# A vision block on one core: batch 0 gets an order of its own, the last value product is split around the first queries and keys, four output tiles are converted in batch 1

**Profiler page.** How to read it: one execution, slowest core, us unless ns; L and a number is a source line. 1 busy time by engine, 2 the same in 40 slices (tenths; PEclk the granted TensorE clock), 3 DMA queues, 4 the chain that set the end, 5 groups by cost and what they waited for, 6 DMA issues and landing times.

```text
span 999.3 us, 18971 instructions
## 1 busy us (share of the span) xinstructions
PE 888.6 (89%) x6976; PEld 455.8 (46%) x6976; DVE 736.6 (74%) x1398; ACT 494.4 (49%) x1053; POOL 478.9 (48%) x531
## 2 busy tenths in 40 slices
PE   1628999999989969999999999999999999999565
PEld 0225555555544425444544544454454445444321
DVE  7998887986521476677787687787777877877845
ACT  6863434756521565455455455555454554554510
POOL 3253233656542335355464554554654554645521
PEclk9778999999999979999999999999999999999788
DMA  8925576566556678978878978889798788888641
GB/s 337 382 75 146 172 201 173 176 201 168 181 171 189 144 165 160 182 133 176 174 129 163 169 147 160 164 147 166 149 155 163 134 172 175 135 168 162 130 80 53
DMA packets 370459, 165.50 MB, mean 166 GB/s; under 512 B 324160, under 2 KB 352576, under 8 KB 370368
## 3 DMA queue, kind: packets, MB, share of 16 engines
q1 hardware_dynamic: 370368, 164.30, 73.6%
HBM read 50.87 MB, written 33.69 MB: 85 GB/s over the span
## 4 chain that ended last, share of the span: by engine, by line
PE 49%; DVE 9%; DMA 5%; POOL 3%; ACT 2%; issue 2%; SPq 1%; DVEq 0%; ACTq 0%
PE pj L264 41%; PE pj L1444 4%; DMA xs<-x_dram 2%; PE sc L1423 2%; DVE negmax L1155 2%; DVE sc L1153 2%; ACT pr L1321 1%; PE ops L1433 1%; POOL psp L1024 1%; PE ops L1435 1%; DMA wt<-psp 1%; PE ops L1434 1%; DMA ot<-osp 1%; POOL hb L1019 1%; DVE hb L1183 1%
## 5 line engine op out<-in xcount | busy, mean ns | idle before, releaser
L264 PE MATMUL pj<-wt,xt 128*128 128x512 f16 x1488 | 336.6, 383 | 8.0 <-DMA xt<-xs 4.6
L1024 POOL TENSOR_TENSOR psp<-pr,psp 128x512 f16<-128x512 f32 x128 | 153.1, 1196 | 202.7 <-ACT psp L1326 202.7
L1321 ACT ACTIVATE pr<-sc,negmax 128x128 f32<-128x128 f32 x512 | 145.8, 368 | 200.6 <-DVE negmax L1157 200.3
L264 PEld LDWEIGHTS pj<-wt,xt 128*128 128x128 f16 x1488 | 142.7, 98 | 177.8 <-issue 10.0
L264 PE MATMUL pj<-wt,ot 128*128 128x512 f16 x816 | 188.4, 385 | 9.8 <-DMA ot<-osp 8.9
L264 PE MATMUL pj<-wt,xs 128*128 128x512 f16 x768 | 174.5, 381 | 1.6 <-DMA xs<-x_dram 1.6
L1024 POOL TENSOR_TENSOR qs<-qr,qs 128x512 f16<-128x512 f32 x64 | 86.4, 1350 | 93.8 <-ACT qs L1314 78.0
L264 PEld LDWEIGHTS pj<-wt,ot 128*128 128x128 f16 x816 | 77.8, 99 | 101.9 <-issue 10.9
L264 PEld LDWEIGHTS pj<-wt,xs 128*128 128x128 f16 x768 | 72.7, 98 | 85.5 <-issue 4.2
L1133 DVE SCALAR_TENSOR_TENSOR qr<-pj,coef,sinp 128x256 f32<-128x256 f32 x64 | 30.7, 480 | 90.4 <-ACT sinp L1302 47.6
L1155 DVE TENSOR_REDUCE negmax<-sc 128x4 f32<-128x512 f32 x128 | 88.5, 691 | 4.4
(11 more groups left out here) (161 smaller groups left out, 1334.7 us busy)
## 6 DMA issues: line engine op xcount, KB each, us to landing
kl<-k_dram SPq DMA_DIRECT2D x23, 512.0 KB, 3.3
k_dram<-kst SPq DMA_DIRECT2D x32, 256.0 KB, 3.4
x_dram<-xs SPq DMA_DIRECT2D x15, 512.0 KB, 3.6
vh_dram<-vh SPq DMA_DIRECT2D x16, 264.0 KB, 3.6
vh<-vh_dram SPq DMA_DIRECT2D x32, 132.0 KB, 2.6
wt<-in_L_attn_wv SPq DMA_DIRECT2D x8, 512.0 KB, 7.2
wt<-in_L_attn_wk SPq DMA_DIRECT2D x8, 512.0 KB, 15.7
wt<-in_L_attn_wq SPq DMA_DIRECT2D x8, 512.0 KB, 10.2
```

Source lines behind the costliest of these rows:

```text
L264: last = pe.matmul(pj[:, bank], a(k), wt[:, m, k, hf, part], start=(k, n) == (0, 0), stop=(k, n) == (NA - 1, 2))
L1024: pool.tensor_tensor(out_, full, high, ALU.subtract).then_inc(done, 1)
L1321: last = act.activation(pr[:, g % 2, j], sc[:, w % 4, j], ACT.Exp, bias=negmax[:, w, j:j + 1])
```

**Old kernel.**

| | before |
|---|---|
| median of 3 runs | 1001.19 us (1000.62 to 1001.2) |
| the profiled execution's own time | 1001.14 us |
| its span | 999.3 us |
| mean granted clock of TensorE | 0.961 |
| TensorE (PE) busy | 888.6 us, 89% |
| VectorE (DVE) busy | 736.6 us, 74% |
| ScalarE (ACT) busy | 494.4 us, 49% |
| GpSimd (POOL) busy | 478.9 us, 48% |

**Task.**

```python
h = _L0_tok_ref(L0_tok_log_dt, x, L0_tok_B, ...)          # K = 2 * Re(sum over n of C' * exp(dtA * l)), l < 1024
n = _layernorm(h)
q, k, v = rotary(n @ wq.T), rotary(n @ wk.T), n @ wv.T
p = softmax(where(causal, q @ k.T * hd ** -0.5, -1e30))   # per head
h = h + (p @ v) @ wo.T
m = _layernorm(h)
iscale = max(abs(m), axis=1) / 127
i8 = clip(round(m / iscale), -127, 127)
h = h + (i8 @ qweight_t) * iscale * wscale + bias
```

**Change tried.**

- The value product of the last chunk writes to the two banks of ops instead of pj. Its second half is multiplied after the first queries and keys.
- Batch 0 leaves the common loop on all five engines and gets a list of its own, in which softmax waves of batch 0 stand between the products of batches 0 and 1 and their rotations.
- In it the SyncE queue turns the rows of batch 2 (normed_turned(2)) after the second queries of batch 1, and loads the output weights in other places.
- The last four of the eight output weight tiles are converted (out_highs, out_lows) in waves 0 to 3 of batch 1; the load of wscale and bias moves from wave 2 to wave 5 there.

The diff, cut; where the loop now starts at 1, conditions on i are simplified in it.

```diff
         NEXT_LAST, LAST_ROWS = NCH - 2, NCH - 1
 
+        def values_bank(n, hf):
+
+            return ops[:, hf].rearrange("p k t -> p (k t)") if n == LAST_ROWS else pj[:, hf]
+
         def load_rows(sp, n, rows_):
 
...
@@ -272,7 +276,7 @@
                 pe.wait_ge(tile_low, NA)
                 pe.wait_ge(scale_rdy, 2)
             need(pe, v_low, 2 * (n - 1) + hf + 1)
-            product(pe, V, hf, hf, lambda k: turned[:, 0, k], lambda k: turned[:, 1, k], v_full)
+            product(pe, V, hf, values_bank(n, hf), lambda k: turned[:, 0, k], lambda k: turned[:, 1, k], v_full)
 
         xs_rows = xs[:].rearrange("p r n -> p (r n)")
...
@@ -941,34 +945,50 @@
             turn_rows(sp, LAST_ROWS, xt[:], last_halves)
             store_rows(sp, LAST_ROWS, last_halves)
             normed_turned(0)
+            store_values(sp, NEXT_LAST)
             for n, words in enumerate(w8_words):
                 sp.dma_start(words, w8.rearrange("(k p) n -> p k n", p=P)[:, 4 * n:4 * n + 4]).then_inc(w8_in, 16)
-            store_values(sp, NEXT_LAST)
             load_out(W_OUT[0:2])
+            queries_turned(0, 0)
+            keys_turned(0, 0)
             store_values(sp, LAST_ROWS)
-            queries_turned(0, 0)
+            normed_turned(1)
             for hf in range(2):
                 load_values(0, hf)
-            keys_turned(0, 0)
-            normed_turned(1)
+            load_out(W_OUT[2:4])
+            for w in range(2):
+                probabilities_turned(0, w)
             queries_turned(0, 1)
-            load_out(W_OUT[2:4])
-
-            for i in range(LAST):
+            for w in range(2, 4):
+                probabilities_turned(0, w)
+            keys_turned(0, 1)
+            queries_turned(1, 0)
+            load_out(W_OUT[4:5])
+            for w in range(4, 6):
+                probabilities_turned(0, w)
+            keys_turned(1, 0)
+            load_out(W_OUT[5:6])
+            for w in range(6, WAVES):
+                probabilities_turned(0, w)
+            queries_turned(1, 1)
+            load_out(W_OUT[6:8])
+            load_values(1, 0)
+            normed_turned(2)
+            outputs_turned(0, 0)
+            load_residual(0)
+
+            for i in range(1, LAST):
                 for w in range(WAVES):
                     if w == 0:
                         keys_turned(i, 1)
                     probabilities_turned(i, w)
-                    if i == 0 and w < 4:
-                        load_out(W_OUT[4 + w:5 + w])
                     if w == 1:
                         if i >= 2:
                             quantised_turned(i - 2)
                         queries_turned(i + 1, 0)
                     if w == 2:
-                        if i:
-                            outputs_turned(i - 1, 1)
-                            load_values(i, 1)
+                        outputs_turned(i - 1, 1)
+                        load_values(i, 1)
                         keys_turned(i + 1, 0)
                     if w == 3:
                         queries_turned(i + 1, 1)
...
@@ -1050,9 +1070,22 @@
             weights8(range(4, 6))
             keys_low(0, 0)
             weights8(range(6, NA))
+            for w in range(2):
+                probabilities_low(0, w)
             queries_low(0, 1)
-
-            for i in range(LAST):
+            for w in range(2, 4):
+                probabilities_low(0, w)
+            keys_low(0, 1)
+            queries_low(1, 0)
+            for w in range(4, 6):
+                probabilities_low(0, w)
+            keys_low(1, 0)
+            for w in range(6, WAVES):
+                probabilities_low(0, w)
+            queries_low(1, 1)
+            outputs_low(0, 0)
+
+            for i in range(1, LAST):
                 for w in range(WAVES):
...
@@ -1208,31 +1241,46 @@
             values_low(dve, NCH - 3, 1)
             for hf in range(2):
                 values_low(dve, NEXT_LAST, hf)
-            for hf in range(2):
-                values_low(dve, LAST_ROWS, hf)
+            values_low(dve, LAST_ROWS, 0)
             queries_rotated(0, 0)
             keys_rotated(0, 0)
+            values_low(dve, LAST_ROWS, 1)
+            for w in range(3):
+                maxima(0, w)
             queries_rotated(0, 1)
-
-            for i in range(LAST):
+            maxima(0, 3)
+            keys_rotated(0, 1)
+            out_lows(W_OUT[0:1])
+            queries_rotated(1, 0)
+            out_lows(W_OUT[1:2])
+            normalise(0, 0)
+            for w in range(4, 6):
+                maxima(0, w)
+            keys_rotated(1, 0)
+            maxima(0, 6)
+            normalise(0, 1)
+            maxima(0, 7)
+            normalise(0, 2)
+            queries_rotated(1, 1)
+            normalise(0, 3)
+            out_lows(W_OUT[2:4])
+            normalise(0, 4)
+
+            for i in range(1, LAST):
                 for w in range(WAVES):
-                    if w == 0 and i:
+                    if w == 0:
                         keys_rotated(i, 1)
-                    if w == 6 and i:
+                    if w == 6:
                         residual(i - 1, 0)
...
@@ -1344,20 +1394,40 @@
             rows_high(act, LAST_ROWS, last_rows, last_halves)
             for hf in range(2):
                 values_high(act, NEXT_LAST, hf)
-            for hf in range(2):
-                values_high(act, LAST_ROWS, hf)
+            values_high(act, LAST_ROWS, 0)
             act.wait_ge(coef_rdy, 5)
             queries_sine(0, 0)
             queries_high(0, 0)
             keys_sine(0, 0)
             keys_high(0, 0)
+            values_high(act, LAST_ROWS, 1)
+            probabilities(0, 0)
             queries_sine(0, 1)
+            probabilities(0, 1)
             queries_high(0, 1)
+            probabilities(0, 2)
+            keys_sine(0, 1)
+            probabilities(0, 3)
+            keys_high(0, 1)
             out_highs(W_OUT[0:1])
-
-            for i in range(LAST):
+            queries_sine(1, 0)
+            out_highs(W_OUT[1:2])
+            queries_high(1, 0)
+            probabilities(0, 4)
+            keys_sine(1, 0)
+            probabilities(0, 5)
+            keys_high(1, 0)
+            for w in range(6, WAVES):
+                probabilities(0, w)
+            queries_sine(1, 1)
+            out_highs(W_OUT[2:3])
+            queries_high(1, 1)
+            outputs_high(0, 0)
+            out_highs(W_OUT[3:4])
+
+            for i in range(1, LAST):
                 for w in range(WAVES):
-                    if w == 0 and i:
+                    if w == 0:
                         keys_sine(i, 1)
                     if w == 1:
...
@@ -1452,27 +1520,46 @@
                 values(pe, NCH - 3, xt, hf)
             for hf in range(2):
                 values(pe, NEXT_LAST, ot_rows, hf)
-            for hf in range(2):
-                values(pe, LAST_ROWS, xt, hf)
-            pe.wait_ge(v_low, 2 * LAST_ROWS + 1)
+            first, second = range(4), range(4, NA)
+            values(pe, LAST_ROWS, xt, 0)
+            pe.wait_ge(v_low, 2 * NEXT_LAST + 1)
             queries(0, 0)
-            pe.wait_ge(v_low, 2 * LAST_ROWS + 2)
+            pe.wait_ge(v_low, 2 * NEXT_LAST + 2)
             keys(0, 0)
+            values(pe, LAST_ROWS, xt, 1)
             pe.wait_ge(q_rot, 1)
-            queries(0, 1)
+            queries(0, 1, first)
             scores(0, 0)
+            queries(0, 1, second)
             pe.wait_ge(k_rot, 1)
             keys(0, 1)
-
-            for i in range(LAST):
+            pe.wait_ge(q_rot, 2)
+            queries(1, 0)
+            pe.wait_ge(v_low, 2 * NCH)
+            weigh(0, 0)
+            pe.wait_ge(k_rot, 2)
+            keys(1, 0, first)
+            scores(0, 1)
+            keys(1, 0, second)
+            weigh(0, 1)
+            pe.wait_ge(q_rot, 3)
+            queries(1, 1)
+            for w in range(2, 4):
+                weigh(0, w)
+            pe.wait_ge(k_rot, 3)
+            keys(1, 1, first)
+            weigh(0, 4)
+            keys(1, 1, second)
+
+            for i in range(1, LAST):
                 for w in range(WAVES):
-                    if w == 0 and i:
+                    if w == 0:
                         scores(i, 0)
-                    if w == (4 if i else 3):
+                    if w == 4:
                         scores(i, 1)
                     if w >= 3:
                         weigh(i, w - 3)
-                    elif i:
+                    else:
                         weigh(i - 1, 5 + w)
                     if w == 0:
                         if i >= 2:
```

More of the change, by code:

```diff
@@ L249, in values_high @@
             need(act, v_stored, 32 * n)
-            act.activation(vh[:, 16 * hf:16 * hf + 16, 0:HD], pj[:, hf].rearrange("p (j d) -> p j d", d=HD), ACT.Copy,
+            act.activation(vh[:, 16 * hf:16 * hf + 16, 0:HD], values_bank(n, hf).rearrange("p (j d) -> p j d", d=HD), ACT.Copy,
                            scale=V_SHIFT / X_SCALE).then_inc(v_high, 1)
```

(36 more changed lines are left out.)

**Forecast.** The prediction took TensorE to bound the kernel: batch 2's rows landing 4.4 us before the old start of its queries, with a little from batch 1, 5 us in sum, gave 996.0 us, between 987.0 and 1000.5 us.

**Effect.** The kernel now needs 0.62% more time.

The changed kernel takes 1007.94 us (median of 4 runs, 1007.49 to 1008.43); the kernel before took 1000.9 us beside it (4 runs, 1000.6 to 1001.2). The ratio is 1.0062 with a 95% interval of 1.0047 to 1.0076: slower, where faster was forecast. The profiled execution took 1007.49 us, its span is 1005.6 us, 6.3 us more than before.

The account below looks back on a forecast made before the run.

Parts of the forecast that it names:

- TensorE bounds the kernel from here on: From batch 0's start-up on, nearly every later slice shows PE at 9 tenths, so time won there stays won.
- The scores of heads 16 to 31 come about 8 us earlier: In batch 0, these scores, at 356.56 us before, come about 8 us earlier, still waiting about 5 us for turned keys.
- the third weighing ends at 360 us: In batch 0, the third weighing would end at 355 us without waits; with them at 360 us.
- The sixth probabilities and the softmax behind them hold the queue: Before batch 2: 3.2 us turn, another 7 us, then 4.9 us landing; rows land about 375 us, 4.4 us before old query start.
- Four conversions of 1.27 us hide on VectorE in batch 1: Four conversions of 1.27 us leave VectorE's batch 0 for batch 1, where they were expected to hide.
- batch 1 adds a little to the gain: A little from batch 1 joins the 4.4 us at batch 2's queries, 5 us in sum.
- the way to the other side: Batch 2's rows issued late and conversions holding batch 1's first output product lose 3 us: 1004 us; slower by over 0.2%: 0.10.

**Why the prediction was wrong.**

The prediction said 996.0 us, faster; the kernel took 1007.94 us against 1000.9 us. **The main cause: the conversions of four output weight tiles, moved into waves 0 to 3 of batch 1, stand ahead of the next wave's maxima in VectorE's list and make VectorE wait for ScalarE.** In the trace of the changed kernel the whole loss, 6.5 us, arises in batch 1, at waits that end with these conversions or with work that stands behind them. With three of these conversions placed just behind those maxima the kernel took 1001.71 us, with them put back into batch 0 999.94 us, without them 999.61 us. The second cause explains why nothing was won: the turn of batch 2's rows is issued so late that TensorE waits 10.54 us for it; with the line that issues it moved up by some 20 us the kernel took 999.7 us. So either one mended is enough to bring the time back to that of the kernel before. With the early turn and without the conversions it took 988.56 us; that kernel's output product uses four of the tiles twice, so the time shows what the two faults cost and is not that of a finished kernel.

Step by step:

- *TensorE bounds the kernel from here on, so what batch 0 wins or loses stays.* Right. The scores of batch 2 begin 6.5 us later and the span is 6.3 us longer.
- *The scores of heads 16 to 31 come about 8 us earlier, after a wait that costs 5 us with the clock, and the third weighing ends at 360 us.* Right: 348.90 us instead of 356.56 us; 3.82 us of wait, and 12 matmuls in 4.45 us where two undisturbed stretches of 12 took 2.75 us, 5.5 us in all; the third weighing begins at 359.45 us.
- *The sixth probabilities and the softmax behind them hold the queue, so that batch 2's rows are in place at about 375 us and the queries of batch 2 start 4.4 us earlier than before.* The right mechanism, but the delay was larger than reckoned. The turn was issued at 371.36 us and took 5.9 us to land, not 4.9 us (the median of such turns over the whole kernel before was 5.5 us); the queries began at 377.42 us, 1.95 us earlier, of which 0.86 us was there before the change had begun to act. And the sum left out what a 10.54 us wait does to the clock, though it had counted just that for the shorter wait before: 18 matmuls took 5.86 us instead of 4.04 us. The gain of 1.95 us less these 1.8 us is next to nothing.
- *Four conversions of 1.27 us hide on VectorE in batch 1, and batch 1 adds a little to the gain.* Wrong, and here the sign was lost: in place of a small gain batch 1 lost 6.5 us. The step gave no reason. By busy time there was room for 5 us, as VectorE was busy for 22.94 of 37.70 us in that stretch of the kernel before (length, then PE, PEld and DVE):

```profile
378.30:416.00 37.70, 35.35 (x337) 17.54 (x336) 22.94 (x53) 19.81 (x50) 16.63 (x21) 1.00 0.87 177
```

But VectorE works its list in order. The low part of a tile needs the high part, which ScalarE makes at the end of its own wave, so VectorE stood still for 3.03, 2.38 and 2.77 us ahead of three conversions, and the maxima of the next wave, the exponentials and the scores of the second half waited behind them. The kernel before had its conversions in the waves of batch 0, but there ScalarE made the high part one wave ahead (`out_highs(W_OUT[w + 1:w + 2])` in the wave of `out_lows(W_OUT[w:w + 1])`), and VectorE waited for it only once, for 0.33 us. The change put both into the same wave. No run gave back this lead alone.

The loss in batch 1 adds up from the two traces: 4.57 us at the scores, 1.64 us at the output product, 0.62 us (scores in 1.47 us instead of 0.85 us) and 2.02 us (the next 30 matmuls in 8.81 us instead of 6.79 us) for the clock, less a 2.35 us wait of the kernel before that is gone: 6.5 us.

The prediction named the late rows and the conversions as the way to the other side, at a loss of 3 us and 1004 us, and gave a slower kernel a chance of 0.10. It saw both and priced them at less than half of the 7 us measured: it put the conversions' wait at the output product, which is the small part, and not at the maxima.

The Trainium skill, page "Perfetto Trace Analysis", section "Optimization Strategy", advises interleaving stages with different limits and making the dependency behind a gap start sooner. The traces agree that the second half is needed: batch 0 interleaved with the products gave 1007.94 us, and 988.56 us once the rows' turn started sooner and the conversions were left out.

**What to carry to other kernels.**

Where each engine works a static list, ask of a moved piece of work not whether the engine has room, but what it waits for when its turn comes and what stands behind it. Three conversions moved from ahead of the next maxima to just behind them gave back 6 of the 8 us that all four cost. When a stage is made to run ahead, follow the next stage's input back through the issuing queue as well, since a transfer issued behind unrelated waits can take the whole gain, as batch 2's rows did here. Two such faults can cover each other: the early turn alone gave 0.7%, the conversions left out 0.8%, both 1.9%.

**What the runs showed of the hardware.**

The turn of batch 2's rows landed 5.9 us after its issue, where the two turns of such rows with a landing time took 4.9 us at the median in the kernel before. In the stretch from 360 to 380 us the transfers of the queue fill the 16 DMA engines:

```profile
q1 hardware_dynamic: 9277, 4.44, 100.7%
...
xs<-x_dram SPq DMA_TRANSPOSE x1, 5.9
```

That the crowding made it later is not shown, and other turns of such rows speak against it: in the kernel before one landed in 4.8 us in a stretch (400 to 420 us) where the same share was 104.3%, in the changed kernel one took 6.4 us where it was 76.8% (320 to 340 us). Over the whole of either kernel the median was 5.5 us before and 5.8 us after, so the 4.9 us of two turns was a short one.

After the 10.54 us without a matmul, 18 matmuls of 512 columns took 5.86 us, 0.33 us each, against 4.04 us, 0.22 us each, at a granted clock of 1.00. The granted clock was 0.50, the lower of its two levels (1.2 GHz), from 377.4 to 380.5 us and 1.00 (2.4 GHz) from 381.5 us on: it rose within this stretch. The Trainium skill, page "TensorE: Matmul & The Clock Gate", section "Wait — 56ns, not 53.3ns?", gives 426.7 ns from start to start for such a matmul at 1.2 GHz and 215.7 ns at 2.4 GHz. The trace agrees: the 0.33 us lie between the two, as part of the stretch ran at either level, and the 48 matmuls in 10.52 us of the kernel before, 0.219 us each, are near the second figure.
